# A graph network's setup: layer 0 projected between the list stages, three opening gather groups in room of their own, the tally in four buffers

**Profiler page.** The page is one execution under the profiler, slowest core; times in us unless marked ns, Lnnn a source line. Parts: engine busy times, 40 slices in busy tenths (PEclk is TensorE's granted clock), DMA queues, the critical chain, the costliest instruction groups (busy, mean ns, idle before and its releaser), DMA issues.

```text
span 4317.4 us, 55593 instructions
## 1 busy us (share of the span) xinstructions
PE 2595.6 (60%) x15379; PEld 2230.9 (52%) x15414; DVE 2131.3 (49%) x4743; ACT 352.6 (8%) x977; POOL 2641.5 (61%) x2751
## 2 busy tenths in 40 slices
PE   4587667466675667658744447833334666656654
PEld 2477666466663666644444444433333656546553
DVE  6554344343443334456555656522226766297745
ACT  0000000000000000014200002400000000000000
POOL 0667772777763777740377770177774777567771
PEclk7555555555555555559755557855555777667766
DMA  1122221222222222317722224711111111111110
GB/s 32 40 61 59 56 58 38 57 57 53 56 43 55 56 54 57 68 34 308 236 53 50 53 45 186 304 26 26 26 26 29 31 31 29 21 36 30 29 26 12
DMA packets 175143, 275.17 MB, mean 64 GB/s; under 512 B 88497, under 2 KB 91017, under 8 KB 162533
## 3 DMA queue, kind: packets, MB, share of 16 engines
q0 software_dynamic: 87552, 94.95, 13.1%
q1 hardware_dynamic: 86281, 177.57, 12.1%
q10 hardware_dynamic: 1200, 1.20, 0.2%
HBM read 161.45 MB, written 110.86 MB: 63 GB/s over the span
## 4 chain that ended last, share of the span: by engine, by line
POOL 53%; issue 19%; PE 17%; DVE 7%; DMA 2%; ACT 0%; POOLq 0%; SPq 0%; DVEq 0%; ACTq 0%
POOL ring L635 31%; POOL ring L617 23%; PE ps L1148 6%; PE ps L1006 3%; PE ps L1068 1%; PE ps L954 1%; PE ps L870 1%; PE ps L1008 1%; PE ps L860 1%; DMA ring<-x_table,idx_now 0%; PE ps L1096 0%; DVE onehot L1356 0%; PE ps L977 0%; DVE arena L1620 0%; PE ps L918 0%
## 5 line engine op out<-in xcount | busy, mean ns | idle before, releaser
L617 POOL DMA_INDIRECT ring<-gat_table,idx_now x1248 | 1196.2, 958 | 606.0 <-issue 379.0
L1068 PE MATMUL ps<-ring,onehot 128*128 x3328 | 667.5, 384 | 945.6 <-DMA ring<-rel_table,idx_now 533.3
L1068 PEld LDWEIGHTS ps<-ring,onehot 128*128 128x128 f32 x3328 | 632.4, 292 | 987.4 <-issue 987.2
L635 POOL DMA_INDIRECT ring<-rel_table,idx_now x782 | 749.2, 958 | 601.0 <-ACT idx_now L790 363.2
L1006 PE MATMUL ps<-arena 128*128 128x80 f32 x2496 | 843.9, 442 | 63.5 <-issue 60.4
L635 POOL DMA_INDIRECT ring<-x_table,idx_now x694 | 663.0, 955 | 285.6 <-issue 209.1
L1006 PEld LDWEIGHTS ps<-arena 128*128 128x128 f32 x2496 | 668.9, 327 | 75.5 <-issue 75.1
L1008 PEld LDWEIGHTS ps<-pick_ends,arena 128*88 128x88 f32 x2496 | 507.8, 263 | 0.0
L1008 PE MATMUL ps<-pick_ends,arena 128*88 (+1 forms) x2496 | 461.3, 255 | 0.0
L1350 DVE TENSOR_SCALAR onehot<-iota,node_of,count 128x128 f32<-128x128 f32 x832 | 224.2, 368 | 399.6 <-PE ps L1068 392.1
L1620 DVE TENSOR_SCALAR arena<-ps,tile_code 128x512 bf16<-128x512 f32 x550 | 367.2, 738 | 0.3 <-DVE gat_nodes L1650 0.2
(11 more groups left out here) (300 smaller groups left out, 2379.5 us busy)
## 6 DMA issues: line engine op xcount, KB each, us to landing
arena<-node_rows SPq DMA_DIRECT2D x208, 256.0 KB, 3.3
rel_table<-arena SPq DMA_DIRECT2D x48, 1056.0 KB, 4.0
rel_table<-arena SPq DMA_DIRECT2D x48, 1024.0 KB, 3.9
ring<-gat_table,idx_now POOLq DMA_INDIRECT x1248, 2.5
ring<-rel_table,idx_now POOLq DMA_INDIRECT x782, 2.5
ring<-x_table,idx_now POOLq DMA_INDIRECT x694, 2.5
arena<-in_L_gnn_W SPq DMA_DIRECT2D x4, 1040.0 KB, 8.8
gat_nodes<-ends_table SPq DMA_DIRECT2D x3, 1000.0 KB, 4.7
```

Of the source, the lines that this page charges most:

```text
L617: pool.indirect_dma_start(out=ring[:, b, k, :], out_offset=None, in_=gat_table, in_offset=bass.IndirectOffsetOnAxis(ap=idx_now[:, 2 * b + ...
L635: pool.indirect_dma_start(out=rows[:, b * HALF + k, :], out_offset=None, in_=table, in_offset=bass.IndirectOffsetOnAxis(ap=idx_now[:, b, k ...
L1068: ins = pe.matmul(flat[:, bass.ds(to[k], D)], onehot[:, q, k, :], rows_flat[:, bass.ds(row[k], D)], start=False, stop=False, skip_group_ch ...
```

**Starting point.**

| what | us |
|---|---|
| time, median of 3 runs | 4319.97 (4319.46 to 4320.49) |
| the profiled execution's own time, and its span | 4319.18, 4317.4 |
| GpSimd (POOL) busy | 2641.5 (61%) |
| TensorE (PE) busy | 2595.6 (60%) |
| VectorE (DVE) busy | 2131.3 (49%) |
| share of the chain that ended last: POOL, issue, PE, DVE | 53%, 19%, 17%, 7% |

**Computes.**

```python
h = (x @ W).reshape(N, 8, 8)
alpha_s = einsum('nhc,hc->nh', h, a_src); alpha_d = einsum('nhc,hc->nh', h, a_dst)
e = leaky_relu(alpha_s[src] + alpha_d[dst], 0.2)
m = segment_max(e, dst); ex = exp(e - m[dst])
alpha = ex / (segment_sum(ex, dst)[dst] + 1e-16)
out = segment_sum(h[src] * alpha[:, :, None], dst).reshape(N, 64) + b
...
# the second block (relational convolution) divides by counts of edges per (destination, edge type)
cnt = segment_sum(ones, dst * 65 + edge_type)
```

**Patch.** Layer 0's projection moves on TensorE to between the count of tiles and the list products; all its evictions go to ScalarE, and the sync engine stores its table ahead of the node rows. The list products come in another order, each with a signal of its own, and source indices are made from the first. The first three groups of layer 0 land in a new place of the arena (`extra`), so seven groups can be staged before the loop weighs one. The tally has four buffers instead of two. VectorE's self logits, node table and segment work are cut into parts and put between the marks of the tally, TensorE's key transposes between its halves, and ScalarE takes over the spreading of the keys and two evictions. Several temporaries and list tiles get other addresses.

```diff
+AHEAD = 3
...
         ring = sb("ring", [P, DEEP, RUN, D + HEADS])
+        extra = arena[:, 0:AHEAD * RUN * (D + HEADS)].rearrange("p (a s c) -> p a s c", a=AHEAD, s=RUN)
...
+        relhot_more = arena[:, 4 * SL:4 * SL + REL * HALF].bitcast(BF16).rearrange("p (q r k) -> p q r k", q=2, k=HALF)
...
+        iota_s, tile_of, tmp_s = (y[:].rearrange("p t f -> p (t f)")[:, n * STEPS:(n + 1) * STEPS] for n in range(3))
+        tmp_s2 = work[:, 2 * TILES * D - STEPS:]
...
+        def rows_at(r, i, b):
+
+            if r.layer == 0 and isinstance(i, int) and i < AHEAD:
+                return extra[:, b]
+            return ring[:, b]
+
+        def relhot_at(q):
+
+            return relhot[:, q] if q < 2 else relhot_more[:, q - 2]
...
+            def store_table(r):
+                r.table_ready.wait(sp, 1)
+                sp.dma_start(gat_table.rearrange("(p t) f -> p t f", t=TILES), ht).then_inc(r.table[0].sem, 16)
+
...
+            store_table(gats[0][1])
             sp.wait_ge(rows_ready, 1)
             sp.dma_start(node_rows.rearrange("(b p) e -> p b e", p=ENDS),
                          onehot_T[0:ENDS, 0, 0:4, :]).then_inc(rows_stored, 16)
             sp.wait_ge(rows_stored, 16)
             sp.wait_ge(keys_read, 1)
             for pj, r in gats:
-                r.table_ready.wait(sp, 1)
-                sp.dma_start(gat_table.rearrange("(p t) f -> p t f", t=TILES), ht).then_inc(r.table[0].sem, 16)
...
-                            out=ring[:, b, k, :], out_offset=None, in_=gat_table,
+                            out=rows_at(r, i, b)[:, k, :], out_offset=None, in_=gat_table,
...
-            act.wait_ge(rows_T, 1)
-            act.copy(onehot_T[0:ENDS, 0, 0:4, :], ps[0:ENDS, 0, :].rearrange("p (b e) -> p b e", e=P)).then_inc(rows_ready, 1)
...
+            def project_inputs(pj, r):
+
+                source_logits = small[:, 0, :].rearrange("p (t h) -> p t h", h=HEADS)
+
+                def turned(g):
...
+                turned(0)
+                for g, (t, n) in enumerate(GROUPS):
+                    if g + 1 < len(GROUPS):
+                        turned(g + 1)
+                    pj.mm.wait(act, g + 1)
+                    width = D + 2 * HEADS
+                    p = ps[:, (7, 4)[g % 2], 0:n * width].rearrange("p (a f) -> p a f", f=width)
+                    act.copy(ht[:, t:t + n, :], p[:, :, 0:D + HEADS])
+                    act.copy(source_logits[:, t:t + n, :], p[:, :, D + HEADS:]).then_inc(pj.out.sem, 1)
+                pj.out.wait(act, len(GROUPS))
+                act.sem_inc(r.table_ready.sem, 1)
...
+            def first_lists(r):
+
+                act.wait_ge(sources_ready, 1)
+                for b in range(DEEP):
+                    stage_run(r, b, b)
+                act.wait_ge(key_ends, 1)
+                act.copy(first_key, ps[:, 6, 0:STEPS]).then_inc(key_ends_out, 1)
+                act.copy(last_key, ps[:, 7, 0:STEPS]).then_inc(key_ends_out, 1)
+                act.wait_ge(rows_T, 1)
+                act.copy(onehot_T[0:ENDS, 0, 0:4, :], ps[0:ENDS, 5, :].rearrange("p (b e) -> p b e", e=P)).then_inc(rows_ready, 1)
+                act.wait_ge(keys_ready, 1)
+                act.copy(key_s, key.unsqueeze(2).broadcast_to([P, STEPS, HEADS])).then_inc(keys_spread, 1)
+                for g in range(0, ITERS, 4):
+                    n = min(4, ITERS - g)
+                    act.wait_ge(keys_T, g // 4 + 1)
+                    act.copy(key_T[:, g:g + n, :], ps[:, 5 + g // 4 % 2, 0:n * P].rearrange("p (i e) -> p i e", e=P))\
+                       .then_inc(keys_out, 1)
+                for b in range(AHEAD):
+                    r.gathered[b].wait(act, 16 * RUN)
+                    stage_run(r, DEEP + b, b)
+
+            project_inputs(*gats[0])
+            first_lists(gats[0][1])
             for pj, r in gats:
...
-                else:
+                if r.layer:
                     act.wait_ge(columns_loaded, 16 * 2)
                     project(pj, bias_column[:, r.layer - 1:r.layer])
...
+                    for b in range(DEEP):
+                        stage_run(r, b, b)
+                else:
                     act.wait_ge(end_rows_T, 1)
                     act.copy(end_row[:], ps[0:ENDS, 7, 0:4 * P].rearrange("p (b n) -> p b n", n=P)[:, :, 0]).then_inc(end_rows_out, 1)
...
-                    if not (isinstance(i, int) and i >= ITERS - DEEP):
+                    staged_already = r.layer == 0 and isinstance(i, int) and i < AHEAD
+                    if not (staged_already or isinstance(i, int) and i >= ITERS - DEEP):
                         r.weighed.wait(act, i + 1)
                         stage_run(r, i + DEEP, b)
...
-            pe.matmul(ps[:, 7, 0:STEPS], ones[0:TILES - 1, :], tmp_s[0:TILES - 1, :], start=True, stop=True)\
+            pe.matmul(ps[:, 3, 0:STEPS], ones[0:TILES - 1, :], tmp_s[0:TILES - 1, :], start=True, stop=True)\
               .then_inc(tiles_counted, 1)
+            project(0, gats[0][0], x, D + 2 * HEADS)
+            gats[0][0].out.wait(pe, len(GROUPS))
             pe.wait_ge(picks_ready, 1)
-            for q in range(4):
+            for q in (1, 0, 2, 3):
                 for b in range(EB):
                     ins = pe.matmul(ps[:, q, 0:STEPS], lists[:, q, b, :], pick[:, b, :],
                                     start=b == 0, stop=b == EB - 1)
-            ins.then_inc(picked, 1)
+                ins.then_inc(picked, 1)
             for q in (1, 2):
                 for b in range(EB):
                     ins = pe.transpose(ps[:, 3 + q, b * P:(b + 1) * P], lists[:, q, b, :], ident[:])
             ins.then_inc(lists_turned, 1)
+            pe.wait_ge(keys_ready, 1)
+            pe.matmul(ps[:, 6, 0:STEPS], row_first, key, start=True, stop=True)
+            pe.matmul(ps[:, 7, 0:STEPS], row_last, key, start=True, stop=True).then_inc(key_ends, 1)
+            pe.wait_ge(lists_read, 1)
+            clear_sums()
             pe.wait_ge(edge_lists_ready, 1)
             for b in range(4):
-                ins = pe.transpose(ps[0:ENDS, 0, b * P:(b + 1) * P], node_of[:, b * ENDS:(b + 1) * ENDS], ident[:])
+                ins = pe.transpose(ps[0:ENDS, 5, b * P:(b + 1) * P], node_of[:, b * ENDS:(b + 1) * ENDS], ident[:])
             ins.then_inc(rows_T, 1)
-            pe.matmul(ps[:, 1, 0:STEPS], row_first, key, start=True, stop=True)
-            pe.matmul(ps[:, 2, 0:STEPS], row_last, key, start=True, stop=True).then_inc(key_ends, 1)
+
+            def turn_keys(m):
...
+            def tally(half, q):
+                to = places(0, half)
+                pe.wait_ge(rel_hot, half * 2 + 2)
+                for k in range(HALF):
+                    ins = pe.matmul(flat[:, bass.ds(to[k], REL)], onehot_h[:, q, :, k], relhot_at(q)[:, :, k],
...
+            for half in range(4):
+                tally(half, half)
+            pe.wait_ge(keys_spread, 1)
+            for m in range(7):
+                turn_keys(m)
+                tally(4 + m, m % 4)
+            tally(11, 3)
+            with pe.Fori(3, 10) as j:
+                for q in range(4):
+                    tally(j * 4 + q, q)
+            pe.wait_ge(end_rows_ready, 1)
+            pe.wait_ge(keys_out, 7)
+            for b in range(4):
+                ins = pe.transpose(ps[0:ENDS, 7, b * P:(b + 1) * P], others[:, b * ENDS:(b + 1) * ENDS], ident[:])
+            ins.then_inc(end_rows_T, 1)
+            with pe.Fori(10, 13) as j:
+                for q in range(4):
+                    tally(j * 4 + q, q)
+            pe.wait_ge(counts_read, 1)
 
             for pj, r in gats:
-                project(r.layer, pj, x if r.layer == 0 else y, D + 2 * HEADS)
+                if r.layer:
+                    project(r.layer, pj, y, D + 2 * HEADS)
                 r.table_ready.wait(pe, 1)
...
-                    pe.wait_ge(keys_ready, 1)
-                    for g in range(ITERS):
...
-                    clear_sums()
-                    pe.wait_ge(end_rows_ready, 1)
...
-                    def tally(half, q):
-                        to = places(0, half)
-                        pe.wait_ge(rel_hot, half * 2 + 2)
-                        for k in range(HALF):
-                            ins = pe.matmul(flat[:, bass.ds(to[k], REL)], onehot_h[:, q, :, k], relhot[:, q, :, k],
-                                            start=False, stop=False, skip_group_check=True)
-                        ins.then_inc(rel_counted, 1)
-                    with pe.Fori(0, ITERS) as i:
-                        tally(i * 2, 0)
-                        tally(i * 2 + 1, 1)
-                    pe.wait_ge(counts_read, 1)
                 clear_sums()
...
-            attention_weights(0)
...
+            attention_weights(0)
+            v.wait_ge(loaded, 48)
+            v.sem_inc(gats[0][0].inp.sem, 1)
...
+            def mark(half, q):
+                if not (isinstance(half, int) and half < 4):
+                    v.wait_ge(rel_counted, half - 3)
```

(187 more changed lines are left out.)

26 lines of the change are left out of this document (10 added, 16 removed).

**Outcome.** The kernel now needs 1.6% less time.

| | before | after |
|---|---|---|
| median time, us | 4319.72 (4314.6 to 4320.49, 4 runs) | 4252.02 (4246.99 to 4262.56, 4 runs) |
| ratio after / before, 95% interval | | 0.9844 (0.9829 to 0.986) |
| span of the profiled execution | 4317.4 | 4245.2 |
| first marks of the tally, first product, sums read | 110.51, 111.67, 215.76 | 61.94, 67.01, 163.93 |
| first look-up of layer 0's loop | 227.72 | 176.19 |

A forecast was written before the change was run, and what follows sets the result against it. Setup, set by VectorE and TensorE, then layer 0's GpSimd gathers were taken as the bound. An earlier tally end (39 us) plus fewer groups behind the ring's wait (14) made 53 us: 4267 us, between 4247 and 4290.

The forecast's parts named there:

- Gathers set the layer's end, one every 1.25 us, and the ring, not the start of the gathers, is their limit.: Layer 0's loop: GpSimd's gathers, 20 us a group against TensorE's 15.3, set the end; earlier gathers by themselves are worth little.
- 22 groups of 20 us: Layer 0 before the change: groups left after the first weighing at about 236, taking 441 us, to end near 677.
- the seven groups: Ahead of layer 0's loop: seven groups land by about 193; the eighth waits until the fourth is weighed.
- Three groups in room of their own are worth 60 - 46 = 14 us.: Layer 0's ring: 19 groups instead of 22 remain, behind a point 46 us later, for 14 us more gain.
- The segment work and the self logits, 27 us, go under the tally.: Setup: 21 us of segment work and 6 us of self logits are to run under the tally.
- The projection fills TensorE's idle ahead of the list products and pushes them back about 4 us.: Setup on TensorE: the 11.3 us projection fills 9.0 us of idle and may delay the list products about 4 us.
- The tally takes 96 us, plus some 8 for key transposes, from near 70 to near 177.: Setup's tally: about 1.85 us a half, plus transposes; it ends near 177 instead of 215.8, 39 us earlier.
- Four buffers take VectorE's answer out of the cycle and the tally from 105 to 96 us.: Tally: a half falls from 2.02 us to about 1.85, products of 1.18 with 0.65 of issue in front.
- The way to the other side: VectorE's parts starve TensorE, so that a half takes 3.1 us.: Tally: VectorE's parts between marks, with gathers slowing both, make the tally end near 231 and the time about 4322.

**Why the prediction was right, and where its sum fell short.**

The main cause of the 67.7 us is that layer 0's loop starts 51.5 us earlier (176.19 instead of 227.72) and that GpSimd, whose gathers set the layer's end, has 19 groups left instead of 22 when it first has to wait for a ring buffer. In the traces that wait ends 7.6 us earlier (229.54 instead of 237.17) and the gathers behind it take 384.2 us instead of 443.7: 67.1 us, against 67.2 at the layer's end and 67.7 in the time.

- *Gathers set the layer's end, one every 1.25 us, and the ring, not the start of the gathers, is their limit.* Right, and shown by a run: with the table's store put later the first gather moved from 55.3 to 74.7 us, and the layer's gathers ended 1.6 us later, because a 21.4 us wait before the ring shrank to 3.6. Two sizes were off without effect on the time: 22 groups of 20 us are 440 us and not 441, and the seven groups had been issued by 208 us and not 193, since these gathers took 1.37 us each on the average.
- *Three groups in room of their own are worth 60 - 46 = 14 us.* Right. With that room alone taken away the gathers ended 16.1 us later, 1.3 of them from a tally that ended later in that run, and the ratio to the kernel before rose by 12.5 us.
- *The segment work and the self logits, 27 us, go under the tally.* Right in kind and size: with that work put ahead of the tally again the layer ended 25.9 us later and the kernel took 26 us more by the ratio.
- *The projection fills TensorE's idle ahead of the list products and pushes them back about 4 us.* The shift came out at 5.2 us, but from two errors that nearly cancel, which is luck. The projection takes 18.5 us there instead of 11.3, with a granted clock of 0.50 where it had 0.92. And the product that counts the tiles, behind which the projection stands, starts 4.2 us earlier (26.35 instead of 30.59), since VectorE no longer stands at the attention weights for a small load that landed at 17.6 us; with these weights alone put back it started at 30.33. The prediction had left out both.
- *The tally takes 96 us, plus some 8 for key transposes, from near 70 to near 177.* This is the step that failed: the tally's end came 13 us earlier than that. From the first product to the reading of the sums it ran from 67.0 to 163.9, 96.9 us with the transposes in it, so by this count 10 of the 13 us are the length and 3 the start. Counted from VectorE's first mark (the writing of a half's one-hot tiles), as the 105 us before were, it ran from 61.9 and took 102 us: 5 for the length and 8 for the start. Two terms were mis-sized, and 3 us stood in the sum without a term (70 + 96 + 8 is 174). The 26 transposes, put between halves in seven sets, cost some 1.4 us and not 8, because a half has TensorE's own issue in front of it (0.40 us where halves are written out) and four transposes lengthened it only from 1.58 to 1.81 us. And VectorE was done with the lists at 61.9 us and not near 70: each list product has its own signal and ScalarE spreads the keys (1.9 us of VectorE before), so VectorE worked under the products and was done 2.1 us behind the last of them instead of 10.6. From its first mark to the first product 5.1 us passed, 3.9 more than before, in which TensorE mostly cleared the tally's sums; before, it cleared them under the segment work.
- *Four buffers take VectorE's answer out of the cycle and the tally from 105 to 96 us.* The size was nearly right by luck; the reason was wrong. VectorE's answer wasn't in the cycle of the kernel before, as these lines of VectorE and TensorE show (start, length, engine, line, count, idle before):

```profile
118.49 0.69 DVE L1356 TENSOR_TENSOR onehot<-iota_k,node_h 128x1024 bf16<-128x1024 bf16 x1 [1.16 <-PE ps L954]
119.10 0.42 DVE L1312 TENSOR_TENSOR relhot<-iota_rel,rel_of 128x520 bf16<-128x520 bf16 x1
```
```profile
118.99 1.18 PE L954 MATMUL ps<-relhot,onehot 128*128 128x65 bf16 x8 [0.65 <-issue]
121.16 1.19 PE L954 MATMUL ps<-relhot,onehot 128*128 128x65 bf16 x8 [0.99 <-DVE onehot L1356]
122.97 1.18 PE L954 MATMUL ps<-relhot,onehot 128*128 128x65 bf16 x8 [0.62 <-issue]
```

The one-hots written from 118.49 on are those of the fifth half and were done at 119.52; its products start at 121.16. What stands in front of them is the turn of TensorE's loop, about 1.0 us of idle instead of 0.63, although the profile names VectorE. The loop before turned after two halves, 1.99 us a half; the new one turns after four, 1.90 a half, and with two buffers and all else as in the changed kernel it was 1.90 too. The rest of the fall comes from the first twelve halves, which are written out and took 18.7 us where twelve of before took 24. No run changed the loop alone, so its share is read from these paces. What four buffers do is keep VectorE's segment work from starving TensorE: with two buffers TensorE waited up to 3.95 us for marks, the tally took 104.0 us instead of 96.9, and the layer ended 8.2 us later.
- *The way to the other side: VectorE's parts starve TensorE, so that a half takes 3.1 us.* It happened for single halves only: the longest wait for a mark was 3.47 us, and a half took 1.86 us on the average.

The places of the stages give the whole sum. Between the list work and the self logits lay 16.7 us, with the projection in them, that no longer stand there. VectorE's list work under the products gives 8.5 us. The products' later end takes 4.3 and the longer way from the first mark to the first product 3.9. That leaves 17 us. The self logits and the segment work, 27.7 us, make it 44.7 at the tally's first product. The tally is 7.2 us shorter, so the sums are read 51.8 us earlier. Of that, 0.3 is lost up to the first look-up, and three groups fewer give 15 to 16: 66 to 68 in all. The runs that took one thing away bear out the segment work (26) and the room (15 to 16). The first 17 us belong to the projection's place, to the list products' order and to the attention weights; with these weights alone at their old place the layer ended 5.7 us later in the changed kernel, and moving them alone in the kernel before brought 1.0 us there. The projection's place and the products' order weren't undone by a run of their own, so their shares are read from the two traces.

**What to carry to other kernels.**

When a producer runs ahead into a ring, its end is the moment at which the ring first comes free plus its own pace times what is left: more places ahead pay the producer's pace less the consumer's for each place (here 20.0 - 15.1 us a group), and starting the producer earlier pays nothing while it waits for the ring. Work of one engine that is paced by issue has gaps in which short instructions cost a fraction of their length (here 0.23 us of 1.03), so before adding their lengths to a sum, look at the idle in front of each piece. When the profile names another engine for an idle, look up when that engine's work for this very piece was done; here it had been done 1.6 us before, and more buffers didn't change the pace. Work moved into an idle gap of TensorE is better priced at the clock of that gap than at the clock that it had at its old place.

**What the runs showed of the hardware.**

TensorE's clock changed the price of the same projection by 7 us. The rows of the kernel after, by stretch (from and to, length, busy and count by engine, granted clock):

```profile
31.00:46.00 15.00, 15.00 (x63) 12.19 (x62) 5.55 (x13) 5.11 (x16) 0.00 (x0) 0.50 0.05 11
```
```profile
60.00:67.00 7.00, 7.00 (x25) 3.37 (x24) 6.50 (x15) 0.91 (x2) 5.40 (x6) 1.00 0.12 26
```

During the projection the granted clock was 0.50, the 1.2 GHz level, although TensorE was recorded as busy all through; ahead of the tally it was 1.00, the 2.4 GHz level. It rose in between, within the list products: 0.50 from 46.5 to 50.2 us, 0.99 from 50.2 to 59.5. In the kernel before with the attention weights moved alone the projection started 6.5 us earlier and had 0.55 instead of 0.92. The clearing of the tally's sums varied without such a shift: 4.55 us in the kernel after, and 6.43 where the table's store alone was put later, with 0.77 from 61.7 to 66.6 us where the kernel after had 1.00. So with the clock single stages of this setup changed by 2 to 7 us from trace to trace. The Trainium skill ("TensorE: Matmul & The Clock Gate", "Part 1: The HAM clock gate") says that the lower level is the default and that activity releases it. The trace agrees that there are two levels; it shows a release within the list products, and none in the projection, where 15.00 us recorded as busy stayed at 0.50.

TensorE's loop has a price of its own: the same tally half took 1.58 us written out and 1.79 to 1.84 in the loop, with 0.40 and 0.61 to 0.66 us of issue in front of its products, and 2.2 us where the loop turns. The first four halves, written out right behind the clearing of the sums, had no such gap and took 0.98 us each.
